# Value projection moved into three attention cores, masks made a stage earlier, splitting moved to VectorE

## The diff under test

- V of batch 0 stays in the projection, after the loop over K and Q. V of the other three batches (twelve tiles of 128 tokens) is projected in the core, between the first 24 score matmuls. ScalarE evacuates all of V, without its bias; the bias goes through the output weights once and is added to the output's bias.
- The whole context (four batches) and the output weights are loaded in the layernorm stage, the context into the buffers that later hold the exponentials.
- Stores of the split parts are counted by batch: the projection waits for batch 0's and for those whose buffers are used again, the core waits for a batch's parts before it loads them.
- The masks of layer 1 are made by GpSimd in layer 0's experts and kept in DRAM as finished tiles; the projection loads two batches, the core the other two.
- The low parts of x and of the first weights are made by VectorE at the head of the experts, no longer by GpSimd in the router stage.

```diff
+class MaskTiles:
+
+
+    def __init__(self, st, k, mask, out=None):
+        self.k, self.mask, self.out = k, mask, out or [st.sb(f"mask_out{n}", [P, TPB, S], BF16) for n in range(2)]
+        self.raw = [st.sb(f"mask_raw{n}", [P, TPB, S], mask[0].dtype) for n in range(2)]
+        self.raw_loaded, self.stored = ([st.sem(f"mask_{x}{n}") for n in range(2)] for x in ("raw_loaded", "stored"))
+        self.made = st.sem("mask_made")
+
+    def load(self, sp, b):
+        for n in range(2):
+            if b:
+                sp.wait_ge(self.made, 2 * b - 1 + n)
+            sp.dma_start(self.raw[n][:], self.mask[n][b * S:(b + 1) * S].rearrange("(t p) c -> p t c", p=P)).then_inc(self.raw_loaded[n], DMA)
+
+    def store(self, sp, b):
+        for n in range(2):
+            sp.wait_ge(self.made, 2 * b + 1 + n)
+            sp.dma_start(self.k.mask_tiles[n, b], self.out[n][:]).then_inc(self.stored[n], DMA)
+
+    def make(self, pool, b):
+        for n in range(2):
+            pool.wait_ge(self.raw_loaded[n], DMA * (b + 1))
+            if b:
+                pool.wait_ge(self.stored[n], DMA * b)
+            pool.tensor_scalar(self.out[n][:, 0:TPB], self.raw[n][:], 0, MASKED, ALU.is_equal, ALU.mult).then_inc(self.made, 1)
+
+
+def value_tile(pe, ps, ctx, wv, b, t):
+
+    for c in range(DC):
+        mm = pe.matmul(ps, ctx(b)[:, c, t * P:(t + 1) * P], wv[:, c, :], start=c == 0, stop=c == DC - 1)
+    return mm
+
+
+def place_values(act, vp, ps, b, t):
+    return act.copy(vp[:, GROUPS * b:GROUPS * (b + 1), t, :, 0:HD], ps.rearrange("p (g i d) -> p g i d", g=GROUPS, i=GH))
+
+
...
+                if tiles:
+                    tiles.load(sp, 0)
+                if mask and not tiles:
+                    for b in range(2):
+                        for n in range(2):
+                            sp.dma_start(mb[n][:, TPB * b:TPB * (b + 1), :], k.mask_tiles[n, b]).then_inc(mask_loaded, DMA)
+                    sp.wait_ge(mask_loaded, 4 * DMA)
+                sp.wait_ge(parts_stored[0], 4 * DMA)
...
-                with pe.Fori(0, B) as b:
-                    def project(o):
-                        which, m = ORDER[o]
+                for b in range(B):
+                    for o, (which, m) in enumerate(ORDER):
                         pe.wait_ge(rest_done, 4 * b + o + 1)
                         for c in range(DC):
-                            rhs = ctxb[:, c, :] if which else k.XNT[:, c, bass.ds(b * S, S)]
-                            mm = pe.matmul(pj[:, o, :], w[:, which, c, m * P:(m + 1) * P], rhs,
-                                           start=c == 0, stop=c == DC - 1)
+                            rhs = ctx(b)[:, c, :] if which else k.XNT[:, c, b * S:(b + 1) * S]
+                            mm = pe.matmul(pj[:, o, :], w[:, which, c, m * P:(m + 1) * P], rhs, start=c == 0, stop=c == DC - 1)
                         mm.then_inc(proj_full, 1)
-                    pe.wait_ge(ctx_ready, b + 1)
-                    project(0)
-                    project(1)
-                    pe.wait_ge(v_evac, TPB * b + ONE)
-                    for t in range(TPB):
-                        for c in range(DC):
-                            mm = pe.matmul(pv[:, t, 0:D], ctxb[:, c, t * P:(t + 1) * P], w[:, 2, c, :],
-                                           start=c == 0, stop=c == DC - 1)
-                        mm.then_inc(v_full, 1)
-                    project(2)
-                    project(3)
+                for n in range(TPB * V_EARLY):
+                    if n >= 4:
+                        pe.wait_ge(v_evac, n - 3)
+                    value_tile(pe, pv[:, n % 4, 0:D], ctx, wv, n // TPB, n % TPB).then_inc(v_full, 1)
...
+                for n in range(TPB * V_EARLY):
+                    act.wait_ge(v_full, n + 1)
+                    place_values(act, vp, pv[:, n % 4, 0:D], n // TPB, n % TPB).then_inc(v_evac, 1)
...
-                        for t in range(TPB):
-                            dve.wait_ge(v_full, TPB * b + t + 1 + ONE)
-                            dve.tensor_tensor(vp[:, bass.ds(GROUPS * b, GROUPS), t, :, 0:HD],
-                                              pv[:, t, 0:D].rearrange("p (g i d) -> p g i d", g=GROUPS, i=GH),
-                                              bvb[:].rearrange("p (g i d) -> p g i d", g=GROUPS, i=GH), ALU.add).then_inc(v_evac, 1)
...
-                with pool.Fori(0, B // 2) as b2:
-                    for u in range(2):
-                        b = 2 * b2 + u
-                        for o, (which, m) in enumerate(ORDER):
-                            pool.wait_ge(lo_done, 4 * b + o + 1 + ONE)
-                            dst = qk_dram[which, :, bass.ds(GROUPS * b + 2 * m, 2)].rearrange("r g i d t -> (g i d) r t")
-                            pool.dma_start(dst, parts[u][:, o, :, :]).then_inc(stored, DMA)
-                        pool.wait_ge(stored, 4 * DMA * b + 4 * DMA)
+                pool.wait_ge(ones_done, 2)
+                pool.tensor_copy(bvw[:], over(bvc[:], P)).then_inc(ones_done, 1)
+                for b in range(B):
+                    for o, (which, m) in enumerate(ORDER):
+                        pool.wait_ge(lo_done, 4 * b + o + 1 + ONE)
+                        dst = qk_dram[which, :, GROUPS * b + 2 * m:GROUPS * b + 2 * m + 2].rearrange("r g i d t -> (g i d) r t")
+                        pool.dma_start(dst, parts[b % 2][:, o, :, :]).then_inc(parts_stored[b], DMA)
+                    if b in (1, 2):
+                        pool.wait_ge(parts_stored[b - 1], 4 * DMA)
                         pool.sem_inc(parts_free, 1)
...
+        def row(g, t):
+            return (g // GROUPS % 2 * TPB if per_row else 0) + t
+
+        def new_mask(g):
+            return per_row and g >= 2 * GROUPS and g % GROUPS == 0
+
+        LATE = TPB * (B - V_EARLY)
...
+                    if g % GROUPS == 0:
+                        sp.wait_ge(parts_stored[g // GROUPS], 4 * DMA)
                     load_stack(sp, qs[g % STACKS], ks[g % STACKS], qk_dram, g, loaded[g % STACKS])
+
+                def load_mask(b):
+
+                    sp.wait_ge(max_done, GH * TPB * GROUPS * (b - 1))
+                    sp.wait_ge(st_full, 2 * TPB * GROUPS * (b - 1))
+                    for n in range(2):
+                        sp.dma_start(mask[n][:, b % 2 * TPB:(b % 2 + 1) * TPB, :], k.mask_tiles[n, b]).then_inc(mask_loaded, DMA)
...
-                sp.dma_start(w_out[:], wo.rearrange("(c p) n -> p c n", p=P)).then_inc(w_loaded, DMA)
...
+                    if per_row and g % GROUPS == 1 and GROUPS < g < 3 * GROUPS:
+                        load_mask(g // GROUPS + 1)
...
+                    if g >= GROUPS * V_EARLY:
+                        pool.wait_ge(v_evac, LATE)
...
+                    if new_mask(g) and kt == 0 and pair == 0:
+                        pe.wait_ge(mask_loaded, 2 * DMA * (g // GROUPS - 1))
+                    if n == 0 and pair == 0:
+                        pe.wait_ge(v_evac, LATE)
...
+                def late_values(n):
+                    if n >= GH - 1:
+                        pe.wait_ge(v_evac, n - (GH - 1) + 1)
+                    value_tile(pe, ps_st[:, n % (GH - 1), 0:D], ctx, wv, V_EARLY + n // TPB, n % TPB).then_inc(v_full, 1)
+
                 for T in range(GH * AHEAD):
                     scores(T)
+                    if T % 2 and T // 2 < LATE:
+                        late_values(T // 2)
+                    if T == GH * TPB:
+                        for c in range(DC):
+                            mm = pe.matmul(ps_st[:, GH - 1, 0:D], bvw[:, c, :], w_out[:, c, :], start=c == 0, stop=c == DC - 1)
+                        mm.then_inc(bias_full, 1)
...
+                for n in range(LATE):
+                    act.wait_ge(v_full, n + 1)
+                    place_values(act, vp, ps_st[:, n % (GH - 1), 0:D], V_EARLY + n // TPB, n % TPB).then_inc(v_evac, 1)
...
                     step(m)
-                    if m == TPB - 1:
+                    if m == AHEAD - 1:
                         dve.wait_ge(const_loaded, NCONST * DMA)
+                        dve.wait_ge(bias_full, 1)
+                        dve.tensor_tensor(bob[:], bob[:], ps_st[:, GH - 1, 0:D], ALU.add).then_inc(bias_step, 1)
+                        dve.wait_ge(bias_step, 1)
                         dve.tensor_scalar(bob[:], bob[:], k.tg[:, gate:gate + 1], None, ALU.mult).then_inc(bias_step, 1)
...
-            prefetch = [(w[:, j], x.rearrange("(c p) n -> p c n", p=P)) for j, x in enumerate((wq, wk, wv))]
-            prefetch += [(qkb[:, 0, :], bq), (qkb[:, 1, :], bk), (bvb[:], bv),
-                         (ctxb[:], a["ctxT"].rearrange("(c p) n -> p c n", p=P)[:, :, 0:S])]
+            prefetch = [(ctx_of(0), a["ctxT"].rearrange("(c p) n -> p c n", p=P)[:, :, 0:S])]
+            prefetch += [(w[:, j], x.rearrange("(c p) n -> p c n", p=P)) for j, x in enumerate((wq, wk))]
```

(84 more changed lines are left out.)

29 lines of the change are left out of this document (13 added, 16 removed).

## The program it belongs to

```python
def attention(x, ctx):            # layers 0, 1, 3; 16 heads of 16
    q, k, v = layernorm(x) @ Wq + bq, ctx @ Wk + bk, ctx @ Wv + bv
    s = q @ k.T                   # per batch (4) and head (16): 512 x 512
    s = where(mask, s, -big)      # layer 0: one mask for all; layer 1: int32, one per batch; layer 3: causal weights
    return softmax(s * scale) @ v @ Wo + bo

x = x + tanh(g_xattn[i]) * attention(x, ctx)
x = x + tanh(g_ffn[0]) * sum_e(gate_e * (layernorm(x) @ expert_w[e]))   # layer 0: 16 experts, 6 chosen
```

## Where the time went without the edit

| what | value |
|---|---|
| median of 3 runs | 2591.84 us |
| the profiled execution | 2585.85 us |
| its span in the profile | 2584.2 us |
| PE (TensorE) busy | 2016.3 us, 78% of the span |
| DVE (VectorE) busy | 1755.0 us, 68% |
| ACT (ScalarE) busy | 1082.6 us, 42% |
| POOL (GpSimd) busy | 746.2 us, 29% |
| DMA | 291.17 MB, mean 113 GB/s |

### One profiled run, no edit

One profiled execution on the slowest core, in us unless ns is written; L12 is line 12 of the kernel. 1 busy time (PEld: TensorE's weight loads), 2 busy tenths in 40 slices (PEclk: granted clock), 3 DMA queues, 4 the chain that ended last, 5 costly groups with the idle time before them and its releaser, 6 DMA issues. The chain is left out here.

```text
span 2584.2 us, 38424 instructions
## 1 busy us (share of the span) xinstructions
PE 2016.3 (78%) x11814; PEld 1353.6 (52%) x11814; DVE 1755.0 (68%) x4099; ACT 1082.6 (42%) x1794; POOL 746.2 (29%) x668
## 2 busy tenths in 40 slices
PE   6899956997799953329939849999994788873788
PEld 3233335884233332318826739999994322242677
DVE  5777658776777754752344568888887598854775
ACT  3355530003355541113315237777773355540344
POOL 2200020002200012324412015555552354435424
PEclk9899987998799976659979969999997899996999
DMA  4333126006433200023350035545553523205962
GB/s 141 116 76 74 44 76 256 37 0 205 138 69 76 50 17 6 9 92 110 108 165 1 1 147 188 225 181 227 186 214 115 162 70 79 69 20 190 305 199 64
DMA packets 167484, 291.17 MB, mean 113 GB/s; under 512 B 43568, under 2 KB 134192, under 8 KB 160688
## 3 DMA queue, kind: packets, MB, share of 16 engines
q1 hardware_dynamic: 145792, 159.91, 20.6%
q0 software_dynamic: 21552, 129.58, 14.0%
HBM read 208.13 MB, written 74.19 MB: 109 GB/s over the span
## 5 line engine op out<-in xcount | busy, mean ns | idle before, releaser
L1231 PE MATMUL l2f_e_banks<-l2f_e_xT,l2f_e_w1p 128*128 128x256 f32 x2208 | 270.5, 284 | 1.8 <-DVE l2f_e_w1p L1404 1.8
L1231 PEld LDWEIGHTS l2f_e_banks<-l2f_e_xT,l2f_e_w1p 128*128 128x128 f32 x2208 | 268.3, 193 | 2.2 <-issue 2.2
L648 DVE CUSTOM_DVE_ANT_0 l1x_a_junk<-l1x_a_s,l1x_mb 128x512 bf16<-128x512 f32 x256 | 164.8, 689 | 62.2 <-PE l1x_a_s L545 62.1
L983 PE MATMUL l0f_e_po<-l0f_w_parts,l0f_x_parts 128*128 128x512 f32 x768 | 176.1, 392 | 39.2 <-DVEq L1002 39.2
L648 DVE CUSTOM_DVE_ANT_0 l0x_a_junk<-l0x_a_s,l0x_mb 128x512 bf16<-128x512 f32 x256 | 164.8, 688 | 59.1 <-PE l0x_a_s L545 59.1
L983 PEld LDWEIGHTS l0f_e_po<-l0f_w_parts,l0f_x_parts 128*128 128x128 f32 x768 | 145.4, 189 | 69.8 <-DVEq L1001 39.4
L652 DVE TENSOR_REDUCE l3x_a_maxes<-l3x_a_s 128x1 f32<-128x512 f32 x256 | 158.2, 681 | 34.0 <-PE l3x_a_s L545 34.0
L620 ACT ACTIVATE l1x_a_prob<-l1x_a_st 128x1024 f32<-128x1024 f32 x128 | 130.8, 1026 | 113.5 <-PE l1x_a_st L560 113.5
L620 ACT ACTIVATE l0x_a_prob<-l0x_a_st 128x1024 f32<-128x1024 f32 x128 | 130.8, 1026 | 112.5 <-PE l0x_a_st L560 112.5
L620 ACT ACTIVATE l3x_a_prob<-l3x_a_st 128x1024 f32<-128x1024 f32 x128 | 126.3, 1024 | 103.9 <-PE l3x_a_st L557 103.9
L1410 DVE TENSOR_TENSOR l2f_e_ht<-l2f_e_hidden,l2f_e_ht 128x256 fp32r<-128x256 f32 x184 | 163.4, 897 | 1.3 <-ACT l2f_e_ht L1292 0.5
(11 more groups left out here) (570 smaller groups left out, 4522.3 us busy)
## 6 DMA issues: line engine op xcount, KB each, us to landing
leaf_x<-l0f_e_zero SPq DMA_DIRECT2D x12, 1024.0 KB
l3f_t_xg<-leaf_x SPq DMA_DIRECT2D x21, 512.0 KB
leaf_y<-l3f_t_y SPq DMA_DIRECT2D x21, 512.0 KB, 3.8
l3f_t_table<-tleaf SPq DMA_DIRECT2D x3, 3080.0 KB, 13.2
l1f_w<-e1rows SPq DMA_DIRECT2D x8, 1024.0 KB, 5.0
norm<-back SPq DMA_DIRECT2D x16, 512.0 KB, 7.2
qk_parts<-l0x_p_parts POOLq DMA_DIRECT2D x16, 384.0 KB
l0x_qs<-qk_parts SPq DMA_DIRECT2D x96, 64.0 KB, 2.8
```

What stands on the lines that cost most here:

```text
L648: dve.tensor_tensor_reduce(out=junk[:, T % 2, :], in0=ps_s[:, T % SBANKS, :], in1=mb[:, (g // GROUPS * TPB if per_row else 0) + qt, :], sc ...
L983: mm = pe.matmul(po[:, t % BANKS, :], x_parts[:, xp, c, t * P:(t + 1) * P], w_parts[u][:, wp, c, :], start=n == 0 and c == 0, stop=n == le ...
L1231: mm = pe.matmul(ph[n][:, s % HB, 0:BW], w1p[:, wp, c, n, j, :], xT[u][:, xp, c, b * BW:(b + 1) * BW], start=i == 0 and c == 0, stop=i == ...
```

## Expected

Pace set by TensorE in the projection loops, the hand-over from projection to core, and the second layer's mask loads. −17 − 17 − 29 + 12 + 7 + 3 = −41 us, so 2551 us, range 2531 to 2572.

## Timing with the edit

Run time went down by 2.4%.

The changed kernel takes 2527.99 us (median of 4 runs, 2522.93 to 2529.37) against 2589.53 us for the kernel before in the same comparison. The ratio is 0.9761, 95% interval 0.9738 to 0.9783: 61.5 us faster, 3 us under the lower end of the predicted range. The profiled executions differ by 2584.2 − 2527.6 = 56.6 us of span.

What follows compares the result with a forecast made beforehand.

Steps and rivals of the forecast that it cites:

- The step that failed: Experts' head: two VectorE subtractions of 1024 columns before the first matmul, 4 x 0.69 = 2.8 us given back.
- The projections: Projection stages of the first, second and fourth layers: savings of 17, 29 and 17 us.
- A batch without V: First layer's projection: a batch falls from 11.4 to 7.8 us, so 14.5 us leave the four batches.
- Not waiting for the last stores: End of the first layer's projection: the core need not wait for GpSimd's last stores, saving about 3.5 us.
- The early V: Projection: the one early batch of V comes back beside the last splitting, for about 1 us.
- the stretch: Second layer's projection: 69 us, stretched by its masks; with these ready about 40, a saving of 29 us.
- What was given back: Costs set against the savings: 12 us in the cores, 7 in the layernorms, 3 in the experts.
- Late V in the cores: Core openings: twelve tiles of V, mostly hidden in the 24 maxima; 4 us a core, 12 in all, with bias step.
- Loading the context ahead: Layernorm stages: the whole context now loads there, costing 1, 3 and 3 us.
- the masks hide: Experts: the masks made on GpSimd there should hide behind TensorE.
- The way to a slower time: Cores and experts: late V unhidden (33 us), mask making holding VectorE up some 35 us; 2607 us, slower's chance 0.04.

## Afterwards

### Why the prediction was wrong

The change made the kernel 61.5 us faster (2589.5 to 2528.0 us), where 41 us were forecast, 2551 us with a range of 2531 to 2572. Direction and main cause were right. The main cause is that V no longer stands in the loop of the three projections, where TensorE sets the pace: a batch of layer 0 fell from 11.4 to 6.9 us. With V of all batches put back between K and Q, evacuated by VectorE as before and all else as changed, the three projections took 154.4 us instead of 112.4 and the kernel 2564.3 us, so 36 of the 61.5 us were gone again. The masks of layer 1 are the second: left out of the kernel before alone, they were worth 12.9 us. The third was missed.

- **The step that failed: moving the low parts from GpSimd to VectorE was booked as a cost of 3 us in the experts, and the router stage, which they left, got no term.** The low parts are what is left of x and of the first weights when their rounded high parts are subtracted. In the kernel before GpSimd made them in the router stage and was done 21 us before that stage ended, so they look hidden. In fact each GpSimd subtraction held up the copy or the operation on two tiles that VectorE ran beside it until it ended (2.45 us for an operation of 0.42); six were held up, by 10.9 us in all, and VectorE's chain sets the end of that stage. The router fell from 46.4 to 36.2 us; with the subtractions back on GpSimd alone it took 46.9 us and the kernel 2538.95 us, which is inside the predicted range.
- **The projections: forecast −17, −29 and −17 us, measured −20.1, −31.1 and −16.9.** The sum of 63 against 68.1 is about right, in part by luck, since two errors cancel. A batch without V was put at 7.8 us and takes 6.87: the waits for the context, 0.7 to 0.8 us a batch, went as well. Not waiting for the last stores was put at 3.5 us a layer, 10.5 in all; with that wait back alone the projections grew by 3.6 us in all three together, because the loads of the first stacks hold the stage nearly as long. The early V does hide, as forecast: it runs while the last parts are split and the loads land.
- **The masks of layer 1: the stretch was read rightly.** Left out alone they took 13.1 us off that projection, which then lasts 56.3 us, as layer 0's does.
- **What was given back: forecast 22 us, measured 22.6, but not by the same terms.** Late V in the cores, with the step that adds its bias, was charged 12 us. The cores with what follows them grew by 3.9, 5.5 and 6.3 us, and 2.9, 3.1 and 3.9 us of that came in their openings, before the first exponential. With all V taken out of the cores the openings shrank by only 1.8, 1.6 and 2.4 us, the whole cores by 2.2, 0.8 and −0.8, so V itself cost less than was charged. Layer 1's core lasted 291.5 and 295.1 us in two runs whose change lies elsewhere (the low parts back, the stores waited for), against 289.8, so some us of these differences are scatter; the rest stays open. Loading the context ahead cost the layernorms −0.8, 2.3 and 3.3 us, where 7 were charged. The experts grew by 2.1 us for 2.8; with GpSimd making masks there but no VectorE subtractions ahead they took 179.8 us against 178.9 before, so the masks hide.
- **The way to a slower time, late V that does not hide (33 us) and mask making that holds VectorE up in the experts (35 us), did not come about.** V hid for the most part, and VectorE's additions in the experts took 0.48 us beside GpSimd's mask making as without it. For VectorE's subtractions of two tiles there it was luck: each of the three in that time, at 454.53, 476.29 and 498.05 us, began in one of the pauses of about 6 us in which GpSimd waited for the next masks to load. What one would cost that began inside a mask's 7.1 us, no run shows.

The gain is 20.5 us larger than forecast: 10.2 for the router and 5.1 for the projections make up nearly all of the difference in the spans (56.6 against 41), and 4.9 us is what the medians differ by more than the profiled spans (61.5 against 56.6).

### What to carry to other kernels

An engine that finishes long before its stage ends can still lengthen it: compare the mean duration of the same operation with and without its neighbour at work, not only who ends last. Work that nothing waits for until later can go behind a loop, where TensorE would idle while the last results are split, stored and loaded; V behind the loop rather than in it was worth 19 us here (2545.3 against 2564.3 us) before any of it moved to another stage. Before counting a wait as saved, look for the next one that ends at the same time: all but 0.7 to 1.7 us of the stores' landing was hidden behind that of the loads.

### What the runs showed of the hardware

In the router of the kernel before, while GpSimd runs a subtraction that reads two SBUF tiles (2.43 to 2.5 us), VectorE's operations that read two SBUF tiles, and its float32 copy, end only when GpSimd's instruction has ended (1.6 to 2.45 us instead of 0.42, 2.33 instead of 0.29), while reductions and a memset keep their 0.42 and 0.27 us. The Trainium skill, page "SBUF — State Buffer", section "SBUF: two separate sides", says that VectorE and GpSimd share one port pair by an exclusive lock that is held for a whole instruction, and that an operation of VectorE with two SBUF inputs contends for it with a GpSimd instruction that reads SBUF; the trace of the router agrees for the five held-up operations with two SBUF inputs (2.45 us where 0.42 is needed).

VectorE's additions in the experts show nothing of it. There GpSimd spends 58 us on converting int32 masks, 7.1 us for a tile of 128 x 2048 of them, and these additions, which read one operand from PSUM and one tile from SBUF, keep their length. One of them from VectorE's timeline while a mask is made (436.54 to 450.81 us), and two of the subtractions that fell into GpSimd's pauses:

```profile
436.99 0.48 DVE L1070 SCALAR_TENSOR_TENSOR X<-l0f_e_po,l0f_gates,X 128x256 f32<-128x256 f32 x1
...
476.29 1.23 DVE L1065 TENSOR_TENSOR l0f_w_parts<-l0f_w,l0f_w_parts 128x1024 fp32r<-128x1024 f32 x1 [1.35 <-ACT l0f_w_parts L1051]
...
498.05 1.23 DVE L1065 TENSOR_TENSOR l0f_w_parts<-l0f_w,l0f_w_parts 128x1024 fp32r<-128x1024 f32 x1 [1.35 <-ACT l0f_w_parts L1051]
```

GpSimd's masks beside them, single instructions from the whole timeline:

```profile
477.73 7.08 POOL L249 TENSOR_SCALAR l0f_e_mask_out<-l0f_e_mask_raw 128x2048 bf16<-128x2048 int32 x1 [6.25 <-DMA l0f_e_mask_raw<-m]
...
498.44 7.78 POOL L249 TENSOR_SCALAR l0f_e_mask_out<-l0f_e_mask_raw 128x2048 bf16<-128x2048 int32 x1 [6.47 <-DMA l0f_e_mask_raw<-m]
```

The second mask began 0.39 us after a subtraction of VectorE had, and there it was GpSimd's instruction that grew, from 7.08 to 7.78 us, while the subtraction kept its 1.23.

The granted clock of the opening of layer 0's core was 0.50 in the kernel before, with the scores alone, and 0.90 with V between them. With all V behind the projection's loop the opening took 18.7 us at 0.61, with late V 20.5 us: the added matmuls cost 1.8 us there and not the 10.4 us that they take at the end of the projection. How much of this is the higher clock, and how much the time that TensorE had between the row maxima, no run separates.
